# Cross-attention with a mixture of experts on one core: four batches' expert tables summed on TensorE, and one batch of the shared expert moved ahead of the experts

**Trace summary.** How to read it: one execution, slowest core, us unless ns; L and a number is a source line. 1 busy time by engine, 2 the same in 40 slices (tenths; PEclk the granted TensorE clock), 3 DMA queues, 4 the chain that set the end, 5 groups by cost and what they waited for, 6 DMA issues and landing times.

```text
span 435.0 us, 9877 instructions
## 1 busy us (share of the span) xinstructions
PE 341.2 (78%) x2363; PEld 229.1 (53%) x2364; DVE 260.7 (60%) x963; ACT 218.6 (50%) x553; POOL 207.8 (48%) x246
## 2 busy tenths in 40 slices
PE   0699899889789852377997898998989889975860
PEld 0466657557556641245664575665656566643530
DVE  4466877867778786457553454454544454443886
ACT  0666786555647532424652455454554555543430
POOL 1553333168768867853550254454544454535000
PEclk9995975655556555669998899999999999999995
DMA  8712131123324544225424877655645456599512
GB/s 290 275 55 62 57 117 58 60 85 112 128 95 132 176 141 127 87 91 192 164 81 82 104 137 143 140 125 129 138 114 133 110 125 137 119 351 330 173 48 97
DMA packets 82058, 57.84 MB, mean 133 GB/s; under 512 B 58858, under 2 KB 75501, under 8 KB 82032
## 3 DMA queue, kind: packets, MB, share of 16 engines
q1 hardware_dynamic: 63600, 39.60, 33.5%
q0 software_dynamic: 6912, 17.84, 12.3%
q10 hardware_dynamic: 11520, 0.09, 2.1%
HBM read 24.58 MB, written 24.53 MB: 113 GB/s over the span
## 4 chain that ended last, share of the span: by engine, by line
PE 34%; DVE 9%; issue 8%; DMA 5%; POOL 4%; ACT 3%; SPq 2%; another core or an unknown queue 1%; ACTq 1%; DVEq 0%; POOLq 0%
PE bank L734 15%; PE bank L749 12%; DVE x_all L1298 4%; DMA ranked<-ctx_all 3%; PE bank L742 2%; POOL slot_rows L1372 2%; PE bank L740 2%; ACT hh L547 2%; SPq L431 1%; DVE hid L1158 1%; DMA ctx_all<-slot_rows 1%; DVE hh L1163 1%; PE bank L741 1%; ACT ctx_all L588 1%; POOL rows_all L1359 1%
## 5 line engine op out<-in xcount | busy, mean ns | idle before, releaser
L1398 POOL DMA_INDIRECT ranked<-ctx_all x80 | 79.6, 995 | 93.0 <-ACT ctx_all L588 68.5
L749 PE MATMUL bank<-w,hT 128*128 (+3 forms) x560 | 82.3, 279 | 14.1 <-ACT ctx_all L588 6.4
L734 PE MATMUL bank<-w,ctx_all 128*128 x480 | 87.5, 320 | 3.6 <-DMA ctx_all<-slot_rows 3.4
L1372 POOL DMA_INDIRECT slot_rows<-rows_all,slot_k x64 | 70.6, 1103 | 31.9 <-PE bank L734 17.7
L749 PEld LDWEIGHTS bank<-w,hT 128*128 128x128 f16 (+1 forms) x560 | 51.0, 99 | 38.8 <-issue 26.3
L542 ACT ACTIVATE silu<-bank 128x176 f32<-128x176 f32 x112 | 35.5, 317 | 65.0 <-PE bank L734 37.7
L734 PEld LDWEIGHTS bank<-w,ctx_all 128*128 128x128 f16 x480 | 43.2, 99 | 23.4 <-issue 5.1
L1286 DVE COPY hT<-bank 128x384 f16<-128x384 f16 x80 | 28.2, 353 | 40.3 <-PE bank L742 31.4
L1158 DVE SCALAR_TENSOR_TENSOR hid<-bank,silu 128x176 f32<-128x176 f32 x112 | 37.6, 335 | 24.6 <-ACT silu L542 22.4
L1162 DVE TENSOR_TENSOR hh<-hid,hh 128x48 f16<-128x48 f32 x112 | 23.4, 209 | 47.0 <-ACT hh L547 30.9
L588 ACT ACTIVATE ctx_all<-bank,ctx_all 128x256 f32<-128x256 f32 x80 | 37.6, 470 | 23.1 <-PE bank L749 16.0
(11 more groups left out here) (140 smaller groups left out, 576.4 us busy)
## 6 DMA issues: line engine op xcount, KB each, us to landing
wst<-w_dram SPq DMA_DIRECT2D x18, 608.0 KB
w<-ranked SPq DMA_DIRECT2D x16, 512.0 KB, 9.3
slot_rows<-pad_rows SPq DMA_DIRECT2D x17, 144.0 KB
x_all<-x_dram SPq DMA_DIRECT2D x4, 512.0 KB
out_dram<-x_all SPq DMA_DIRECT2D x4, 512.0 KB, 2.9
ctx_all<-ctx_dram SPq DMA_DIRECT2D x1, 1536.0 KB, 10.7
ctx_all<-slot_rows SPq DMA_TRANSPOSE x80
ctx_all<-slot_rows ACTq DMA_DIRECT2D x80, 1.0 KB
```

The source lines that it names most:

```text
L734: i = mm(U[j][:, 0:UP1], xt(2 * part + k), w[:, span(wcol + wpart * WH + k * UP1, UP1)], start=k == 0 and (wpart, part) == (0, 0), stop=k ...
L749: i = mm(y[:, 0:T], hT[0:rows, j, k * P:(k + 1) * P], w[0:rows, span(col, T)], start=start and n == 0, stop=stop and n == len(parts) - 1)
L1372: G.indirect_dma_start(scatter_rows, bass.IndirectOffsetOnAxis(ap=slot_k[:, b * TOPK + k:b * TOPK + k + 1], axis=0), rows32[:, b * ROW32:( ...
L1398: G.indirect_dma_start(ranked, bass.IndirectOffsetOnAxis(ap=pair(m)[1], axis=0), y_sb[:, m % YR, :], None, bounds_check=(TOPK + 1) * TOKEN ...
```

**Timings so far.**

| what | us |
|---|---|
| median of 3 runs (lowest, highest) | 436.74 (436.08, 437.79) |
| the profiled execution, device time | 436.81 |
| its span, first to last instruction | 435.0 |
| device time outside the span | 1.81 |

**Task.**

```python
x = x + _L0_xattn_ref(_layernorm(x, axis=-1), ctx_2048, ...)
x = x + _L0_ffn_ref(_layernorm(x, axis=-1), Wg, W1, W3, W2, Ws1, Ws3, Ws2)

# inside _L0_ffn_ref: 16 experts, 4 chosen per token, and a shared expert for all
combine = zeros((T, E)).at[arange(T)[:, None], topi].add(weights)
h = silu(einsum('td,eid->eti', xt, W1)) * einsum('td,eid->eti', xt, W3)
expert_out = einsum('eti,edi->etd', h, W2)
y = einsum('etd,te->td', expert_out, combine)
z = silu(xt @ Ws1.T) * (xt @ Ws3.T) @ Ws2.T
return (y + z).reshape(B, S, D)
```

**Change tried.** B1 becomes 12, so the shared expert's batch 11 is done ahead of the experts and the tail has four batches, eight units. Each of batches 12 to 15 gets a PSUM bank of its own (`YS`). Behind the last unit PE adds the four tables of each of these batches onto its bank, by fp32 matmuls with the identity as the stationary operand (`sum_parts`, 16 matmuls of 256 columns), and DVE then adds each bank to `x_all` once. DVE's own table adds are the twelve of batches 0 to 11 (`ADDS`): four of them ahead of the first tail unit, eight behind the units. The store of the last group waits for the four adds of the banks.

```diff
+        ADDS = [(0, 0), (1, 0), (2, 0), (0, 1), (1, 1), (2, 1), (0, 2), (0, 3), (1, 2), (1, 3), (2, 2), (2, 3)]
+        AHEAD = 4
...
-        B1 = 11
+        B1 = 12
...
+        YS = [TS, HO, XB, LB]
...
             for n in range(B // CB):
-                sp.wait_ge(acc_done, n + 1)
+                if CB * n < B1:
+                    sp.wait_ge(acc_done, n + 1)
+                else:
+                    sp.wait_ge(SH["y_ready"], B)
...
+                    else:
+                        if n == 2 * first + 2:
                             pe.wait_ge(EX["y_ready"], NT)
-                        wait(pe, SH["y_ready"], b - 1)
-                    pe.wait_ge(SH["hT_ready"], n - 1)
-                    down(SH["dn_mm"], u, Y[0], u * WU, start=u == 0, stop=u == 1)
+                        pe.wait_ge(SH["hT_ready"], n - 1)
+                        down(SH["dn_mm"], u, YS[b - 1 - first], u * WU, start=u == 0, stop=False)
...
-            shared_units(pe, sstep, B1, B, 1, lambda stage, n: None)
+            shared_units(pe, sstep, B1, B, B - B1, lambda stage, n: None)
+
+            def sum_parts(b):
+
+                for k in range(TOPK):
+                    if b == B1:
+                        pe.wait_ge(*part_in(b // CB, k))
+                    i = mm(YS[b - B1][:, 0:T], ident, part(b // CB, k)[:, b % CB * T:(b % CB + 1) * T], start=False, stop=k == TOPK - 1)
+                i.then_inc(sum_mm, 1)
+
+            for b in range(B1, B):
+                sum_parts(b)
...
-                if u == 1 and shared(n, 2, first, last):
+                if u == 1 and first == 0 and shared(n, 2, first, last):
...
             def adds(stage, n):
                 if n < 2 * B:
-                    add_part((n - 2 * B1) // TOPK, (n - 2 * B1) % TOPK)
-
+                    add_part(AHEAD + n - 2 * B1)
+
+            for at in range(AHEAD):
+                add_part(at)
             shared_units(dve, sstep, B1, B, B - B1, adds)
-            dve.wait_ge(SH["y_ready"], B)
-            for n in range(B // CB):
-                for k in range(TOPK):
-                    if n * TOPK + k >= 2 * (B - B1):
-                        add_part(n, k)
+            for b in range(B1, B):
+                dve.wait_ge(sum_mm, b - B1 + 1)
+                xs = x_all[:, span(b * T, T)]
+                V.scalar_tensor_tensor(xs, YS[b - B1][:, 0:T], 1 / WS, xs, ALU.mult, ALU.add).then_inc(SH["y_ready"], 1)
```

More of the change, by code:

```diff
@@ L258, in build @@
         acc_done = sem("acc_done")
+        sum_mm = sem("sum_mm")
         FFN = "xt_mm xt_ready up_mm silu_ready h_ready hhi_ready hlo_ready ht_mm hT_ready dn_mm y_ready".split()
@@ L768, in sstep @@
                 if shared(n, 2, first, last):
-                    if u == 0:
-                        if isinstance(n, int) and first > 0 and n == 2 * first + 2:
+                    if first == 0:
+                        if u == 0:
+                            wait(pe, SH["y_ready"], b - 1)
+                        pe.wait_ge(SH["hT_ready"], n - 1)
+                        down(SH["dn_mm"], u, Y[0], u * WU, start=u == 0, stop=u == 1)
+                    else:
+                        if n == 2 * first + 2:
                             pe.wait_ge(EX["y_ready"], NT)
-                        wait(pe, SH["y_ready"], b - 1)
-                    pe.wait_ge(SH["hT_ready"], n - 1)
-                    down(SH["dn_mm"], u, Y[0], u * WU, start=u == 0, stop=u == 1)
+                        pe.wait_ge(SH["hT_ready"], n - 1)
+                        down(SH["dn_mm"], u, YS[b - 1 - first], u * WU, start=u == 0, stop=False)
             def transpose_table():
@@ L1290, in _, with add_part @@
             expert_pipeline(dve, estep)
-            def add_part(n, k):
+            def add_part(at):
+                n, k = ADDS[at]
                 xs = x_all[:, CB * n * T:CB * (n + 1) * T]
@@ L1296, in add_part @@
                 if k > 0:
-                    dve.wait_ge(S["acc_v"], n * (TOPK - 1) + k)
+                    before = ADDS[:ADDS.index((n, k - 1)) + 1]
+                    dve.wait_ge(S["acc_v"], sum(j < TOPK - 1 for _, j in before))
                 V.scalar_tensor_tensor(xs, part(n, k), 1 / WS, xs, ALU.mult, ALU.add).then_inc(*((S["acc_v"], 1) if k < TOPK - 1 else (acc_done, 1)))
```

**Effect.** Run time went down by 1.1%.

The changed kernel takes **433.49 us** (median of 20 runs, 429.47 to 436.84); the kernel before, run beside it on the same chip, 437.48 (20 runs, 434.79 to 441.32). The ratio is **0.9891, 95% interval 0.9863 to 0.9919**: faster, by 4.0 us by the medians and 4.8 by the ratio (0.0109 x 436.74). Forecast were 6.5 us, from 436.8 to 430.3; the narrow forecast of 429.0 to 431.5 misses the time, the range of 428.6 to 434.4 holds it, and the number nearest to it is the first rival's, 433.9. The ratio leaves out the slowest run of after, the median does not. The profiled execution of after has a span of 430.4 us and a device time of 432.26.

What follows compares the result with a forecast made beforehand. DVE's table add, 27.4% of the chain from the table loads on, was taken as the bound. Span 435.0 - 5.7 (tail) - 0.8 (hand-over) = 428.5, plus 1.81 outside = 430.3 us; narrow forecast 429.0 to 431.5, range 428.6 to 434.4.

Steps and rivals of the forecast that it cites:

- first rival: At the hand-over: the experts' late start passes through, +2.75 us in place of -0.8, giving 433.9 us; chance 0.12.
- Four adds ahead: DVE ahead of the tail: four table adds, 5.12 us, hide in 5.49 us of idle time and cost nothing.
- The units: Tail units: without batch adds, 2.24 us each; eighth product at 415.05, where the tenth stood at 420.60, 5.55 us earlier.
- The sums: PE behind the last down: 16 fp32 matmuls, 32 records 0.232 us apart, add 7.6 us (7.0 to 8.2) to the path.
- fourth rival: PE's sums: fp32 records don't stream, weight loads show at half clock; 23 us, time 445.7; chance 0.06 including a mild form.
- The end: Kernel's end: six trailing adds, 7.68 us, gone; 3.36 us from DVE's last add to the span's end kept, ending at 429.3.
- Tail in all: The whole tail behind the experts: the change is worth 435.0 - 429.3 = 5.7 us.
- Batch 11 at the hand-over: Ahead of the experts: PE free 2.75 us late, swallowed by slack, with clock partly won; -0.8 us, bounds +2.75 and -1.68.
- its sign: In the experts: the seventh tile's up more than 1 us later than 247.80 would show the first rival.
- The second: Rival at the tail's end: PE's clock falls before the sums, +1.7 us, time 432.0; chance 0.13.
- The third: Rival ahead of the tail: early adds don't hide, held or stretched beside POOL's stores, +1.6 to +1.8, about 432.1; chance 0.08.

Runs made afterwards that it cites:

- e2: Changed kernel with no table add ahead of the tail units, the last four behind the last unit beside PE's sums: 434.03 us, ratio 0.9882.
- e4: Changed kernel with batch 11 back in the tail (B1 = 11), its add done by DVE: 436.90 us, ratio 0.9949 to the kernel before.
- e3: The changed kernel again, unedited, on the chip of e1, e2 and e4: 435.03 us, ratio 0.9907 to the kernel before.
- e1: Kernel before with only B1 = 12, batch 11 ahead of the experts: 439.79 us, ratio 0.9984.
- e9: Changed kernel with only PE's wait for the last batch's add moved, to the first expert down: 433.22 us, one execution.
- e10: Changed kernel with only the loading of the first tiles' addresses moved ahead of the shared expert's last two steps: 437.33 us, one execution.
- e11: The changed kernel once more, unedited, on another call: 434.88 us, ratio 0.9897 to the kernel before.
- e8: Changed kernel with addresses loaded before the last two shared steps and the wait for the last batch's add moved to the first expert down: 433.75 us, ratio 0.9838.
- e5: Changed kernel with PE's sixteen identity matmuls placed inside the tail units instead of behind the last downs: 428.42 us, ratio 0.9736.
- e7: e6 plus both hand-over moves, addresses loaded earlier and the wait for the last batch's add moved later: 425.32 us, ratio 0.9661.
- e6: e5 with five table adds ahead of the tail and the seven others moved between product and low part: 426.97 us, ratio 0.9687.

**Why the prediction was right, and where wrong.**

*Four adds ahead* (cost nothing, 5.12 of work against 5.49 of cover): right, 4.62 and 1.08 us to spare. But the prediction didn't ask what they were worth with the sums behind the last downs: nothing that e2 can tell.

*The units* (eighth product 15.68 behind the first, no batch's adds): right, 15.74.

*The sums* (7.6, bounds 7.0 to 8.2): mis-sized, 6.91 behind the last downs. Thirty-two records in 7.07, with 0.379 for the last, stand (7.07 - 0.379) / 31 = 0.216 apart; I took 0.232 between two bounds, and the lower of them, half of the pace at half the clock, was the true one. The line view of after:

```profile
L848 PEld LDWEIGHTS bank<-w,par x32: 188/190/192, 419.4 to 426.0; 128*128 128x128 f32 x32
L848 PE MATMUL bank<-w,par x32: 377/379/379, 419.6 to 426.2; 128*128 128x256 f32 x32
...
L1322 DVE SCALAR_TENSOR_TENSOR x_all<-w,x_all x12: 1215/1219/1220, 395.4 to 417.9; 128x1024 f32<-128x1024 f32 x12
...
L1423 POOL DMA_INDIRECT ranked<-ctx_all x80: 984/984/1967, 248.3 to 401.7; - x80
```

A weight load of 0.190 per record is hidden behind the record before it, as the forecast needed; the fourth rival did not come. *The end* (3.36): right, 3.31. Tail in all: 6.35 where 5.7 was forecast, nearly all of the difference from the sums.

*Batch 11 at the hand-over* (forecast -0.8, bounds +2.75 and -1.68): **this is the step that failed.** With a tail worth 6.35 and 4.0 to 4.8 us measured, it costs 1.6 to 2.4; by e4 against e3 it is 2.8, by e1 1.1 to 1.8. Two things in it were wrong.

The start was mis-sized. "The earlier stall of 1.37 is filled with work" took the row by its label, a late tile. But whether the tile is there or not, PE waits for the last batch's add and loads addresses behind it (e9, e10): the sum had 0.1 us from that add's end to the first up, and it was 0.91 before and is 0.88 in after. So the first up came 9.84 - 6.30 = 3.54 later and not 2.75.

And a gain that was read at the eighth tile was carried unchanged through the other 72. Up to there the forecast came out: counted from the scatter, the up of tile 7 (247.80 before, 249.63 in after; the first tile is 0) stands at 20.46 before and at 19.98, 20.09, 19.96 and 19.95 in after, e2, e3 and e11, 0.4 to 0.5 us earlier. The late start was swallowed, by the 2.04 us of wait for tile 5, which vanished, and by the two steps behind it, 3.22 us in after (246.41 to 249.63) in place of 4.90. But it didn't stay so. At tile 40 these four are 0.2 to 0.9 later than before, and at the last up e2, e3 and e11 are 3.0 to 3.8 later. The up of tile 40 and the last up, before, in e4 and in e3:

```profile
310.90 1.07 PE L734 MATMUL bank<-w,ctx_all 128*128 x6
...
386.88 1.07 PE L734 MATMUL bank<-w,ctx_all 128*128 x6
```

```profile
310.85 1.05 PE L742 MATMUL bank<-w,ctx_all 128*128 x6 [0.86 <-issue]
...
388.82 1.07 PE L742 MATMUL bank<-w,ctx_all 128*128 x6
```

```profile
309.70 0.47 PE L741 MATMUL bank<-w,ctx_all 128*128 x2 [0.18 <-issue]
...
388.59 1.06 PE L741 MATMUL bank<-w,ctx_all 128*128 x6
```

From the one to the end of the other it takes 77.0 us before and 76.6 in after, 79.4 to 80.0 in e2, e3 and e11, but 79.0 in e4 as well, which keeps the hand-over of before. So most of what these three lose in the second half of the experts, against the one profile of before, need not be the hand-over's. Against e4, on their own chip, e1, e2 and e3 are 3.5 us later at the first up, 0.3 to 1.5 at tile 7, 1.6 to 2.1 at tile 40 and 2.5 to 2.7 at the first tail product.

PE's waits from the pause ahead of the first up to the last up don't give the cause either. Before:

```profile
PE bank L749 <- ACT ctx_all L588: 4.5, 9, 0.7
PE bank L749 <- issue: 4.1, 7, 1.4
PE bank L734 <- DMA ctx_all<-slot_rows: 3.4, 2, 2.0
```

in e11, the changed kernel:

```profile
PE bank L756 <- ACT ctx_all L595: 6.8, 12, 1.0
PE bank L756 <- issue: 4.6, 5, 1.6
PE bank L741 <- issue: 2.4, 6, 1.3
```

and in e4:

```profile
PE bank L757 <- ACT ctx_all L596: 6.4, 12, 1.0
PE bank L742 <- DMA ctx_all<-slot_rows: 4.0, 4, 1.8
```

(columns: us in all, times, longest). In e11 the 2.04 for tile 5 is gone, the pause ahead of the first up stands under "issue", and the whole is 15.8 us against 15.0 before; in e3 it is 16.1, in the first profile of after 12.0. It looks as if waits for ACT's scaling had taken the place of those for tiles; but e4 still waits for tiles and has 6.4 for ACT's scaling too, 17.6 in all. What lengthens the second half of the experts stays open; no run here changed ACT's scaling or the number of stores under way.

*The rivals.* The first (433.9) has the nearest number, and not by its mechanism. It was a delay that PE carries on from tile to tile behind 247.80, and its sign, that up more than 1 us later, came in none of the profiles of the seven kernels: the experts end late in six of them, but against before nothing is late yet at tile 7. How a late start turns into a late end is not shown. That its 2.75 us are close to the 1.6 to 2.8 measured is partly luck, and it is because this rival was priced into the range that the range holds the time. The second was seen once, in e8. The third's mechanism is there, with the loser exchanged (below), and costs nothing that can be seen. The fourth did not come.

**What to carry to other kernels.**

A pause that is named after what ended it last may be held by something else as well; before it is counted as filled, list every wait of that engine at that place, and ask which of them stays. A gain that is read at the eighth of eighty tiles is a gain there; what arrives at the end of the stage needs a row of its own, and more than one execution. And where an engine gets work to relieve another, put it into that engine's own pauses and not behind its last instruction: the same sixteen matmuls cost 6.9 us at the end and some 1.5 inside the units (e5: 6.9 less the 5.45 that came back). That holds as long as it has pauses: in e7 PE has none left.

**What the runs showed of the hardware that was not expected.**

POOL's stores beside the early adds: 1.57 and 1.97 us in after, and the longest of the 80 is 1.38 to 1.97 in each of the eleven kernels that have the early adds, where it was 1.084 before, 1.089 in e1 and 1.062 in e2, which have none. DVE's adds beside them stayed at 1.215 to 1.220 in after. So it is POOL that is held, by up to one more of its own length. The Trainium skill, "SBUF — State Buffer", section "Who interferes with whom", names this pair (two SBUF inputs on VectorE, a GpSimd instruction that reads SBUF); the trace agrees that they contend and differs from how the prediction read it, since DVE lost nothing here. The first tail product comes 11.0 us behind the last expert up in after and 11.4 before, so nothing waited for the longer stores there; in e7, e9 and e10 it comes 12.2 to 12.7 us behind, and whether the stores have a part in that is not shown.

Pauses of nearly one length had different ends: before, 1.37 us ahead of the first expert ups ran on into 18 ups of 4.38 us, while at the same place in e1, with 18 ups, and in e4, with the first 12,

```profile
239.25 2.86 PE L734 MATMUL bank<-w,ctx_all 128*128 x18 [1.37 <-issue]
```

```profile
235.03 1.97 PE L742 MATMUL bank<-w,ctx_all 128*128 x12 [1.38 <-DMA ctx_all<-slot_rows]
```

pauses of 1.37 and 1.38 us cost no clock: 2.86 us for 18 ups and 1.97 for 12 are the full rate. Nor did the clock there decide the time: e1, e5 and e6 kept it and have the first tail product 1.15 to 4.63 us later than before, while after, e2, e3 and e11, which lost it, have it 0.56 earlier to 3.63 later. What falls to half the clock in one execution need not in the next, and a forecast should carry both.
